# A decoder layer on one core: what runs before row 0's first scores, what is cleared where, and the order of the long stage

## The chip, the cores and the metric

The kernel runs on one core of one Trainium2 chip. The metric is the device time of one execution in microseconds, median of three runs. The profile and its trace come from one execution.

## The reference, cut to what matters

Eight batch rows go through one layer. `x` is (8, 256, 128), `ctx_1024` is (8, 1601, 128), all float32.

```python
# per row of x (256 x 128), 16 heads of 8, 4 query branches (64 query heads)
q = x @ W_Q + b_Q;  k = x @ W_K + b_K;  v = x @ W_V + b_V      # k, v shared by the branches
q, k = rope(q), rope(k)
w = softplus(q.k / sqrt(8) / sqrt(max(sum(k*k), 1e-6)));  w = causal(w)
w = w * sigmoid(SCALE * w);  w = where(w < sink, 0, w)
out = (w @ v + sink * v_null) / (sum(w) + sink + 1e-6)
x1 = layernorm(x + mean over branches of (out @ W_O[branch] + W_O_bias[branch]))
# cross attention on 1601 context rows, 16 query heads, 8 key heads, quantised inputs, ternary weights
q = bit_linear(x1, wq);  k, v = bit_linear(ctx, wk), bit_linear(ctx, wv)
o = softmax(q.k / sqrt(8)) @ v;  o = layernorm(o) * gamma + beta;  x2 = layernorm(x1 + bit_linear(o, wo))
# one shared expert and 8 routed ones (top 1), swiglu, hidden size 256
out = layernorm(x2 + shared(x2) + routed(x2 * score))
```

`bit_linear` rounds a weight to -1, 0 or 1 by the mean of its absolute values, so the three ternary weights are made once, on the chip, before row 0 uses them.

## The kernel before, in words

**Once.** The queue of SP issues 27 loads of weights and tables (`once`, L309), and then waits for `setup_done`. DVE waits until all 27 have landed, then runs a chain of 41 linked steps: memsets to zero of the whole tiles V1, V2, KS1, QS1, KS2, QS2 and CIN (L1229), two memsets to one of three rows each in KS2 (L1232), two casts of the identity, the ones in V1 and V2, memsets of the eight PSUM banks (L1239), the sums for the ternary weights, the ternary weights themselves, and the products of sinks and biases. PE makes one product and three transposes for the ternary weights in between. DVE's last copy (L1269) raises `setup_done`. PE, ACT, POOL and SP all wait for it before row 0.

**Row 0's own start.** SP loads XIN and the context CIN. `rotate_inputs(0, k)` for k = 0 to 7 then passes PE and DVE in turn: transposes of the inputs, keys with rotation, values, key norms, and four branches of queries. POOL adds the bias of the output projection (`add_bias`), finishes each branch (`rotate_queries`, L530), then splits the queries into three bf16 parts (`split_queries`, L446 to L449), then the keys into two f16 parts (`split_keys`, L455 to L457). SP's `stack_stage1` waits for the query parts, writes them to HBM (L337), reads them back into QS1 in the layout that PE needs (L342, 4 loads); then it waits for the key parts and does the same (L346, L351) into KS1. PE's first scores (L864) wait for both.

**Every row i.** Three stages follow one another on PE. `attention1(i)`: scores of row i (L864), softplus and silu on ACT (L623, L639), causal mask on POOL, threshold on DVE (L1402), values (L925), with the experts of row i-3 in between. `between(i)`, the long stage: its order is the list `BETWEEN`, which PE, DVE and ACT each walk, taking their own part of each step. `m` is one product and one reduction for the row maxima of row i-1's cross attention (L1037, L1486); `s` is two units of the softmax of row i-2 (L1048, L688); `x0` to `x7` (PE) and `x1d` to `x7d` (DVE) are the projections of row i+1; `n1` to `n4`, `p1` and `p2` make the cross queries of row i; `av0` to `av2`, `copy`, `nat`, `norm`, `ctxT` and `y1` end row i's first attention; `up7`, `h7`, `up8`, `h8`, `down8`, `ln3` and `out3` end row i-3. There are 11 `m` and 11 `s`. Each early `m` uses the one bank pair ZP and so waits until DVE has read the `m` before it. `maxima_and_softmax2(i)` is the rest of the maxima and softmax units, with the context's projection at the places in `C_AT`.

**SP's queue** is one list in order for all rows: per row `load_x`, `store` of row i-3, `write_queries2` (needs `p2`), `stack_stage1` of row i+1, `stack_stage2`, `spread_queries2`, the next context (L320, L322), and the maxima. A wait there holds all that stands behind it. In row 0 no `m` or `s` exists, in row 1 no `s`, in row 7 no `x`.

Of the kernel before, what the change touches and what calls it, by code (L numbers as in the profile page):

```python
# [21 lines left out]
F16 = mybir.dt.float16  # L22
BF16 = mybir.dt.bfloat16
ALU = mybir.AluOpType
# [56 lines left out]
C_LAG = 2  # L81
HALF_AT = MX_EARLY + 26


N_WEIGHTS = 27
# [25 lines left out]
    eps_added=1, dve_setup=41,  # L111
# [35 lines left out]
def build(nc, x, ctx_t, wqA, wqB, wkA, wkB, wv, bqA, bqB, bkA, bkB, bv, sinks, vnull, wo, wob,  # L147
          w2q, w2kv, w2o, gamma, beta, gate_w, ffn_g, ffn_u, ffn_d, rope_cos, rope_sin, heads, ident, out):
    ctx = ExitStack()
    with ctx:  # L150
# [6 lines left out]
        sem = {n: ctx.enter_context(nc.semaphore("s_" + n)) for n in PER}  # L157
        weights_in = ctx.enter_context(nc.semaphore("weights_in"))
        pool_setup = ctx.enter_context(nc.semaphore("pool_setup"))
# [137 lines left out]
        def _(sp):  # L297
            once = [(identF[:], ident), (WQA[:], wqA), (WQB[:], wqB), (WKA[:], wkA), (WKB[:], wkB),
                    (WV[:], wv), (BQA[:], bqA), (BQB[:], bqB), (BKA[:], bkA), (BKB[:], bkB),
                    (BV[:], bv.partition_broadcast(P)), (HEADS[:], heads), (COS[:], rope_cos), (SIN[:], rope_sin),  # L300
                    (SINKS[:], sinks.partition_broadcast(P)),
                    (SV[:].rearrange("p h d -> p (h d)"), vnull.partition_broadcast(P)),
                    (WO[:], wo), (PR2_[:, 0:BR * P], wob.partition_broadcast(P)),
                    (W2[:, 0, :], w2q), (W2[:, 1, :], w2kv), (W2[:, 2, :], w2o),
                    (GAM[:], gamma.partition_broadcast(P)), (BET[:], beta.partition_broadcast(P)),
                    (GW[:], gate_w), (FG[:], ffn_g), (FU[:], ffn_u), (FD[:], ffn_d)]
            assert len(once) == N_WEIGHTS
# [26 lines left out]
            def stack_stage1(b):  # L334

                sp.wait_ge(sem["qparts"], at("qparts", b, 1))
                sp.dma_start(q_scr.rearrange("n p t -> p n t"),  # L337
                             QABC[:].rearrange("p n h b t -> p n (h b t)")).then_inc(sem["qscr"], 16)
                sp.wait_ge(sem["qscr"], at("qscr", b, 16))
                for r in range(2):  # L340
                    for row in (64 * r, 64 * r + 24):
                        sp.dma_start(QS1[row:row + 24, :, :], parts_of(q_scr, r, slice(0, 3))  # L342
                                     ).then_inc(sem["qstack"], 16)

                sp.wait_ge(sem["kparts"], at("kparts", b, 1))
# [51 lines left out]
            load_x(0)  # L397
            load_context(0)
            sp.sem_inc(sem["out_free"], 1)
            stack_stage1(0)  # L400
            for i in range(B + 3):
# [9 lines left out]
                if i + 1 < B:  # L411
                    stack_stage1(i + 1)
# [11 lines left out]
        def _(pool):  # L424
# [6 lines left out]
            pool.memset(NHALF[:], -0.5).then_inc(pool_setup, 1)  # L431
            roots = {"n": 0}
# [163 lines left out]
        def _(act):  # L596
# [159 lines left out]
            act.wait_ge(setup_done, 1)  # L756
# [19 lines left out]
        def _(pe):  # L776
# [7 lines left out]
            pe.wait_ge(pool_setup, 4)  # L784
            pe.wait_ge(abs_ready, 4)
            pe.matmul(MISC[:, 0:4], ONES[:], ABS[:], start=True, stop=True).then_inc(abs_sums, 1)
            pe.wait_ge(ternary, 1)
            transposes(MISC[:].bitcast(BF16), [W2N[:, i, :] for i in range(3)], identB[:]).then_inc(ternary_T, 1)
            pe.wait_ge(setup_done, 1)
# [431 lines left out]
        def _(dve):  # L1221

            dve.wait_ge(weights_in, 16 * N_WEIGHTS)
            dve.wait_ge(pool_setup, 4)
            setup = Chain(dve, sem, "dve_setup", 0)
            for dst, value in ((ABS, 0.0),
                               (V1, 0.0), (V2, 0.0), (KS1, 0.0), (QS1, 0.0), (KS2, 0.0), (QS2, 0.0),
                               (CIN, 0.0)):
                setup(dve.memset(dst[:], value))  # L1229
            for r in range(2):  # L1230

                setup(dve.memset(KS2[64 * r + M_ROW:64 * r + M_ROW + 3, :, :, :], 1.0))  # L1232
            setup(dve.tensor_copy(identB[:], identF[:]))
            setup(dve.tensor_copy(identH[:], identF[:]))
            setup(dve.memset(V1[:, :, :, DH:DH + 1], 1.0))
            setup(dve.memset(V2[:, :, :, :, DH:DH + 1], 1.0))

            for v in (*Z, *S, M, ACC, MISC):
                setup(dve.memset(v[:], 0.0))  # L1239

            for col, rows, i in ((0, slice(0, P), 0), (1, slice(0, 64), 1), (2, slice(64, P), 1),
                                 (3, slice(0, P), 2)):
                dve.tensor_reduce(out=ABS[rows, col:col + 1], in_=W2[rows, i, :], axis=AX.X,
                                  op=ALU.add, apply_absolute_value=True).then_inc(abs_ready, 1)
            dve.wait_ge(abs_sums, 1)

            for col, n in ((0, P * D), (1, 64 * D), (2, 64 * D), (3, P * D)):
                setup(dve.tensor_scalar(WSC[:, col:col + 1], MISC[:, col:col + 1], 1.0 / n, 1e-5,
                                        ALU.mult, ALU.max))
            setup(dve.reciprocal(WINV[:], WSC[:]))  # L1250

            for rows, i, col in ((slice(0, P), 0, 0), (slice(0, 64), 1, 1), (slice(64, P), 1, 2),
                                 (slice(0, P), 2, 3)):
                setup(dve.tensor_scalar(W2[rows, i, :], W2[rows, i, :], WINV[rows, col:col + 1], MAGIC,
                                        ALU.mult, ALU.add))
            setup(dve.tensor_scalar(W2, W2, MAGIC, None, ALU.subtract))
            dve.tensor_scalar(W2N[:], W2, -1.0, 1.0, ALU.max, ALU.min).then_inc(ternary, 1)
            setup(dve.tensor_tensor(QC[:], WSC[:, 0:1], WSC[:, 1:2], ALU.mult))
            setup(dve.tensor_scalar(QC[:], QC[:], DH ** -0.5, None, ALU.mult))

            setup(dve.tensor_scalar(SINKS[:], SINKS[:], GATE, None, ALU.mult))
            setup(dve.tensor_scalar(SINKD[:], SINKS[:], GATE * 1e-6, None, ALU.add))
            setup(dve.tensor_tensor(SV[:], SV[:], bcast(SINKS[:], DH), ALU.mult))
            setup(dve.tensor_tensor(BMEAN[:], WOB[:, 0, :], WOB[:, 1, :], ALU.add))
            setup(dve.tensor_tensor(BMEAN[:], BMEAN[:], WOB[:, 2, :], ALU.add))
            setup(dve.tensor_tensor(BMEAN[:], BMEAN[:], WOB[:, 3, :], ALU.add))
            setup(dve.tensor_scalar(BMEAN[:], BMEAN[:], 1.0 / BR, None, ALU.mult))
            dve.wait_ge(ternary_T, 1)
            dve.tensor_copy(W2T[:].rearrange("p n d -> p (n d)"), MISC[:].bitcast(BF16)[:, 0:3 * P]  # L1269
                            ).then_inc(setup_done, 1)  # L1270
            setup.end()
# [30 lines left out]
            def quant_scales(link, stats, root, gain):  # L1302
# [7 lines left out]
                link(dve.tensor_scalar(stats[:, 7, :], stats[:, 5, :], gain, 1.0 / 127.0, ALU.mult, ALU.mult))  # L1310

# [439 lines left out]
```

## Time and profile before

| what | value |
|---|---|
| median of three runs | 1938.44 us (1921.86 to 1945.68) |
| the profiled execution | 1935.88 us, its span 1934.2 us |
| busy, share of the span | PE 69%, DVE 66%, ACT 53%, POOL 24% |
| from 0 to 92 us | DVE 49.47 us, all others under 2 us busy |
| row 0's first scores | at 155.47 us |
| first scores of row 5 | at 1226.37 us |
| the DMA | mean 30 GB/s, 57.65 MB |

Busy time counts an instruction from its start to its end; the idle time in brackets stands before it with what ended it.

### The profile page before, as it was taken

To read this page: it belongs to the slowest core of one execution; us is meant where nothing else is said; L and a number is where in the kernel's file an instruction comes from. 1 tells how busy PE (TensorE), PEld (TensorE's weight loads), DVE (VectorE), ACT (ScalarE), POOL (GpSimd) and SP (SyncE) were. 2 spreads that over 40 slices of the span, in tenths; PEclk is the share of its full clock that TensorE was granted. 3 is DMA by queue.
4 is the path that set the end of the run, shared out by engine and by line. 5 is a ranking of instruction groups with operands and counts; after the bars stand their busy time and mean duration, and the time that the engine had idled before them with its cause. 6 is when DMAs were issued, how large, how long until landed. Compare 5 with 4: busy or idle time off the path is not lost.

```text
span 1934.2 us, 20538 instructions
## 1 busy us (share of the span) xinstructions
PE 1337.2 (69%) x7309; PEld 546.0 (28%) x7309; DVE 1282.0 (66%) x2231; ACT 1034.1 (53%) x1621; POOL 469.8 (24%) x568
## 2 busy tenths in 40 slices
PE   0025625755778688868886888688868783787778
PEld 0011211221132253224322442244225320134147
DVE  3714624787768787878787878787878783762023
ACT  0007517404847864786478647874687472563641
POOL 0023253232412432243124312431243101000000
PEclk9999755655689789978897889788978996897899
DMA  3010012012001200120012001100110001000000
GB/s 122 20 49 14 1 52 75 1 35 85 9 5 70 56 0 8 70 56 1 7 69 56 1 8 69 56 1 8 69 54 0 8 10 36 1 1 4 1 1 6
DMA packets 35398, 57.65 MB, mean 30 GB/s; under 512 B 2984, under 2 KB 27056, under 8 KB 33376
## 3 DMA queue, kind: packets, MB, share of 16 engines
q1 hardware_dynamic: 35296, 56.35, 9.0%
q8 instruction: 57, 0.93, 0.2%
q14 instruction: 45, 0.37, 0.1%
HBM read 42.78 MB, written 13.57 MB: 29 GB/s over the span
## 4 chain that ended last, share of the span: by engine, by line
PE 38%; DVE 20%; ACT 8%; issue 6%; POOL 2%; DMA 1%; SPq 0%; ACTq 0%; POOLq 0%; DVEq 0%
PE ZMA L1061 10%; PE S L1048 7%; DVE PRB L1402 6%; PE S L988 5%; DVE PRB L1486 4%; ACT PRB L688 4%; PE MISC L1015 2%; PE ZMA L925 2%; PE ZP L1037 2%; PE ZMA L781 2%; ACT PRB L623 2%; PE MISC L781 2%; PE ZMA L1037 1%; PE S L982 1%; DMA m_scr<-MT 1%
## 5 line engine op out<-in xcount | busy, mean ns | idle before, releaser
L688 ACT ACTIVATE PRB<-S 128x512 f32<-128x512 f32 (+1 forms) x832 | 454.1, 595 | 272.1 <-PE S L1048 270.5
L1402 DVE SCALAR_TENSOR_TENSOR PRB<-PRB,SINKS 128x384 f32<-128x384 f32 x512 | 314.6, 682 | 140.8 <-ACT PRB L639 140.5
L1486 DVE TENSOR_REDUCE PRB<-ZP 128x2 f32<-128x802 f32 x296 | 292.6, 989 | 133.6 <-PE ZP L1037 133.1
L1048 PE MATMUL S<-QS,KS 64*128 64x512 bf16 (+1 forms) x832 | 263.9, 410 | 113.3 <-ACT PRB L688 71.2
L511 POOL TENSOR_SCALAR_AFFINE_SELECT PRB<-PRB 128x512 f32<-128x512 f32 x256 | 183.0, 748 | 261.5 <-ACT PRB L623 261.4
L1486 DVE TENSOR_REDUCE PRB<-ZMA 128x2 f32<-128x802 f32 x216 | 213.4, 988 | 44.5 <-PE ZMA L1037 44.2
L1061 PE MATMUL ZMA<-PRB,V 128*9 128x512 f32 (+1 forms) x1664 | 234.2, 640 | 0.0
L864 PE MATMUL ZP<-QS,KS 64*128 64x512 bf16 x256 | 126.1, 551 | 133.0 <-DMA KS<-k_scr 68.0
L623 ACT ACTIVATE PRB<-ZP 128x512 f32<-128x512 f32 x256 | 142.3, 625 | 102.0 <-PE ZP L864 93.1
L639 ACT ACTIVATE PRB<-PRB 128x1536 f32<-128x1536 f32 x128 | 181.3, 1473 | 0.3
L1048 PEld LDWEIGHTS S<-QS,KS 64*128 64x128 f16 (+1 forms) x832 | 65.8, 96 | 309.9 <-ACT PRB L688 256.9
L1037 PE MATMUL ZP<-KS,QS 64*128 64x401 f16 x592 | 125.2, 373 | 29.5 <-DVE PRB L1486 28.6
L666 ACT ACTIVATE PR<-S 128x512 f32<-128x512 f32 x72 | 42.7, 594 | 157.1 <-PE S L988 157.1
L925 PE MATMUL ZMA<-PRB,V 128*9 128x512 f32 x768 | 116.8, 728 | 4.5 <-DVE PR L1449 4.5
L504 POOL TENSOR_TENSOR LST<-LST,NHALF 128x2 f32<-128x2 f32 x24 | 16.7, 696 | 377.6 <-DVE LST L1279 377.6
L1037 PE MATMUL ZMA<-KS,QS 64*128 64x401 f16 x432 | 87.4, 363 | 19.8 <-DVE PRB L1486 19.8
L1562 DVE TENSOR_TENSOR PR<-S,PR 128x512 f32<-128x512 f32 x72 | 49.5, 688 | 67.5 <-PE S L988 45.5
L781 PE MATMUL ZMA<-identF,PR 128*128 128x128 f32 x320 | 60.2, 335 | 42.0 <-DVE PR L1431 33.1
L623 ACT ACTIVATE PRB<-ZMA 128x512 f32<-128x512 f32 x128 | 82.0, 641 | 9.4 <-PE ZP L864 9.2
L864 PEld LDWEIGHTS ZP<-QS,KS 64*128 64x128 f16 x256 | 22.7, 100 | 217.0 <-ACT PRB L623 137.0
L988 PE MATMUL S<-XE,FG 128*128 128x256 f32 x256 | 74.3, 416 | 7.7 <-ACT PR L666 7.7
L1015 PE MATMUL MISC<-FD,PR 128*128 128x128 f32 x576 | 78.4, 280 | 0.0
(236 smaller groups left out, 1793.6 us busy)
## 6 DMA issues: line engine op xcount, KB each, us to landing
QS<-q_scr SPq DMA_DIRECT2D x32, 384.0 KB
CIN<-in_ctx_t SPq DMA_DIRECT2D x8, 768.0 KB
q_scr<-PRB SPq DMA_DIRECT2D x8, 768.0 KB, 3.5
KS<-k_scr SPq DMA_DIRECT2D x16, 312.0 KB
k_scr<-KT SPq DMA_DIRECT2D x8, 416.0 KB, 3.8
KS<-k_scr SPq DMA_DIRECT2D x16, 208.0 KB
KS<-k_scr SPq DMA_DIRECT2D x32, 96.0 KB
KS<-k_scr SPq DMA_DIRECT2D x16, 104.0 KB
```

Of the source, the lines that this page charges most:

```text
L511: last = pool.affine_select(out=v, in_=v, compare_op=ALU.is_ge, fill=0.0, base=0, pattern=[[0, BR], [1, P]], channel_multiplier=-1)
L623: act.activation(PRB[:, (u // 3) % 8, u % 3, :, :].rearrange("p b t -> p (b t)"), Z[u % 3][:], ACT.Softplus, scale=ZSCALE).then_inc(sem["z ...
L639: act.activation(v, v, ACT.Silu, scale=GATE).then_inc(sem["gated"], 1)
L688: act.activation(PR2[0:n, u % 8, :], S[u % 2][0:n, :], ACT.Exp).then_inc(sem["sexp"], 1)
L864: last = pe.matmul(Z[u % 3][:], KS1[half(h % 2), h // 2, ts(keys)], QS1[half(h % 2), h // 2, queries * 512:(queries + 1) * 512], start=Tru ...
L925: last = pe.matmul((M, ACC, ACC)[j][c:c + DH + 1, :], V1[:, (0, 0, 1)[j], h, :], PRB[:, h % 8, j, :, :].rearrange("p b t -> p (b t)"), sta ...
L988: last = pe.matmul(dst[:, c * T:(c + 1) * T], w[:, e, ts(c)], XE[:, e - 1, :] if e else X2T[:], start=True, stop=True)
L1037: last = pe.matmul(bank2[:, r, 0:MCOLS], QS2[half(r), b % 2, n, g, ts(t)], KS2[half(r), b % 2, n, CHUNKS[c]:CHUNKS[c] + MCOLS], start=True ...
L1048: pe.matmul(S[u % 2][0:n, :], KS2[half(kv % 2), b % 2, kv // 2, n4 * P:n4 * P + n], QS2[half(kv % 2), b % 2, kv // 2, :, :].rearrange("p g ...
L1061: last = pe.matmul(ACC[32 * c:32 * c + DH + 1, :], V2[0:n, b % 3, n4, 4 * q + c, :], PR2[0:n, (4 * g4 + c) % 8, :], start=n4 == 0, stop=n4 ...
L1402: ins = dve.scalar_tensor_tensor(out=v, in0=v, scalar=SINKS[:, NH * br + h:NH * br + h + 1], in1=v, op0=ALU.is_ge, op1=ALU.mult)
L1486: dve.tensor_reduce(out=MPAIR.rearrange("p t (r x) c -> p t r x c", r=2)[:, t, :, 2 * n + g, c], in_=bank2[:, :, 0:MCOLS], axis=AX.X, op=A ...
```

## The change

SP issues x first, then 14 of the 27 loads (`first`, on their own semaphore), then the other 13. It waits for POOL's clears only before the context, and for KS1 and QS1 before the stacks; in row 0 keys are stacked ahead of queries, in later rows in the order of before. `load_x` of a later row waits for the bias sum of the row before. POOL and DVE clear without waiting for any load. The clears of V1 and V2 as a whole are gone, of CIN only the last block is cleared, KS2 as a whole is not cleared: in each half the 32 rows from row 32 are filled with ones, written as 32-bit words. DVE waits for its own clears, the first 14 loads and POOL's clears, then does row 0's projections; the rest of the setup (`prepare`, 22 steps) follows them. ACT no longer waits for `setup_done`, PE waits for it behind row 0's projections, POOL behind row 0's splits. `BETWEEN` has the same 61 steps in another order; one place in `C_AT` moves from 29 to 28.

```diff
-BETWEEN = ("up7", "m", "av0", "x0", "av1", "h7", "m", "av2", "x1", "up8", "exp", "copy", "x1d", "m", "nat", "x2", "norm", "h8", "m", "ctxT", "x2d", "down8", "m", "ln3", "s", "y1", "x3", "s", "n1", "s", "m", "s", "x3d", "s", "x4", "n2", "xb", "m", "keys", "x4d", "s", "n3", "x5", "x5d", "m", "p1", "n4", "m", "out3", "x6", "s", "p2", "x6d", "s", "x7", "m", "s", "s", "x7d", "m", "s")
+BETWEEN = ("m", "x0", "up7", "av0", "m", "h7", "av1", "x1", "m", "av2", "up8", "exp", "copy", "h8", "nat", "x1d", "norm", "down8", "x2", "m", "ctxT", "s", "ln3", "x2d", "m", "y1", "s", "x3", "s", "n1", "x3d", "m", "x4", "n2", "s", "m", "s", "s", "keys", "x4d", "s", "x5", "n3", "xb", "m", "p1", "s", "x5d", "n4", "m", "x6", "x6d", "s", "m", "x7", "x7d", "s", "m", "s", "p2", "out3")
-C_AT = {MX_EARLY + k: c for k, c in ((7, 3), (10, 4), (13, 5), (16, 6), (19, 7), (22, 8), (29, 9), (32, 10))}
+C_AT = {MX_EARLY + k: c for k, c in ((7, 3), (10, 4), (13, 5), (16, 6), (19, 7), (22, 8), (28, 9), (32, 10))}
+POOL_SETUP = 10
+ONES16 = 0x3C003C00
-N_WEIGHTS = 27
+N_FIRST, N_WEIGHTS = 14, 13
+N_BANKS = 8
...
+            first = [(identF[:], ident), (WKA[:], wkA), (WKB[:], wkB), (BKA[:], bkA), (BKB[:], bkB),
+                     (COS[:], rope_cos), (SIN[:], rope_sin), (WV[:], wv), (BV[:], bv.partition_broadcast(P)),
+                     (HEADS[:], heads), (WQA[:], wqA), (WQB[:], wqB), (BQA[:], bqA), (BQB[:], bqB)]
...
-            for dst, src in once:
-                sp.dma_start(dst, src).then_inc(weights_in, 16)
-            sp.wait_ge(setup_done, 1)
             def load_x(b):
+                if b:
+                    sp.wait_ge(sem["xb"], at("xb", b - 1, 1))
...
             load_x(0)
+            for dst, src in first:
+                sp.dma_start(dst, src).then_inc(first_in, 16)
+            for dst, src in once:
+                sp.dma_start(dst, src).then_inc(weights_in, 16)
+            sp.wait_ge(pool_setup, POOL_SETUP)
             load_context(0)
             sp.sem_inc(sem["out_free"], 1)
-            stack_stage1(0)
+            sp.wait_ge(stage1_clear, 2)
+            stack_keys1(0)
+            stack_queries1(0)
...
             pool.memset(NHALF[:], -0.5).then_inc(pool_setup, 1)
+            pool.memset(V1[:, :, :, DH:DH + 1], 1.0).then_inc(pool_setup, 1)
+            pool.memset(V2[:, :, :, :, DH:DH + 1], 1.0).then_inc(pool_setup, 1)
+            pool.memset(CIN[:, NT - 1, :], 0.0).then_inc(pool_setup, 1)
+            for r in range(2):
+                pool.wait_ge(pool_setup, 7 + r)
+                pool.memset(KS2[64 * r + M_ROW:64 * r + 64, :, :, :].bitcast(U32), ONES16).then_inc(pool_setup, 1)
+            pool.wait_ge(pool_setup, 9)
+            pool.memset(QS2[:], 0.0).then_inc(pool_setup, 1)
+            pool.wait_ge(pool_setup, POOL_SETUP)
...
+            rotate_queries(0, 0)
+            split_keys(0)
+            for br in range(1, BR):
+                rotate_queries(0, br)
+            split_queries(0)
             pool.wait_ge(setup_done, 1)
             add_bias(0)
-            for br in range(BR):
-                rotate_queries(0, br)
-            split_queries(0)
-            split_keys(0)
...
-            act.wait_ge(setup_done, 1)
             act.preload_act_table_set("natural_log_exp_and_others")
...
+            pe.wait_ge(first_in, 16 * N_FIRST)
+            pe.wait_ge(banks_clear, N_BANKS)
             for k in range(8):
                 rotate_inputs(0, k)
+            ternary_weights()
...
-            dve.wait_ge(weights_in, 16 * N_WEIGHTS)
-            dve.wait_ge(pool_setup, 4)
...
+            banks = (Z[2], *S, MISC, Z[0], Z[1], M, ACC)
+            for v in banks:
+                dve.memset(v[:], 0.0).then_inc(banks_clear, 1)
+            for v in (KS1, QS1):
+                dve.memset(v[:], 0.0).then_inc(stage1_clear, 1)
+            dve.wait_ge(banks_clear, N_BANKS)
+            dve.wait_ge(stage1_clear, 2)
+            dve.wait_ge(first_in, 16 * N_FIRST)
+            dve.wait_ge(pool_setup, POOL_SETUP)
...
             for k in range(8):
                 rotate_inputs(0, k)
+            prepare()
```

`prepare()` holds the steps from the identity's casts to the last copy in the order of before, without the memsets of tiles and banks, behind a wait for the 13 later loads. `ternary_weights()` holds PE's product, transposes and waits of before.

## Rows read from the trace of the kernel before

**Rows 1.** The span; stretches: us, busy PE PEld DVE ACT POOL, clock, DMA, GB/s.

```profile
span 1934.2 us, 20538 instructions
...
0.00:92.00 92.00, 1.06 (x5) 0.74 (x5) 49.47 (x47) 1.28 (x1) 0.64 (x8) 1.00 0.20 67
...
114.00:155.50 41.50, 0.03 (x1) 0.04 (x2) 0.00 (x0) 0.00 (x0) 8.30 (x8) 1.00 0.19 73
...
1048.00:1243.00 195.00, 159.03 (x914) 67.25 (x915) 156.97 (x275) 128.45 (x204) 59.02 (x70) 0.86 0.10 33
```

**Rows 2.** DVE in order of time, 0 to 92 us: start, duration, instruction, [idle before].

```profile
26.70 0.06 DVE L1229 MEMSET ABS<- 128x4 f32 x1 [26.70 <-DMA FD<-in_ffn_d]
...
32.35 3.47 DVE L1229 MEMSET QS<- 128x4096 uint32 x1 [0.92 <-DVE KS L1229]
...
63.81 11.15 DVE L1232 MEMSET KS<- 3x13312 f16 x1 [2.83 <-issue]
...
81.20 0.48 DVE L1239 MEMSET MISC<- 128x512 f32 x1 [0.18 <-DVE ZMA L1239]
...
89.29 0.36 DVE L1269 COPY W2T<-MISC 128x384 bf16<-128x384 bf16 x1
```

**Rows 3.** SP's issues in order of time; then one row of the DMA issues.

```profile
7.40 0.43 SPq L309 DMA_DIRECT2D SINKS<-in_sinks  x1
...
WQB<-in_wqB SPq DMA_DIRECT2D x1, 256.0 KB, 3.0
```

**Rows 4.** POOL's instructions by shape over the whole run: busy, mean ns, idle.

```profile
L493 POOL MEMSET QS<- 3x2048 bf16 x16 | 28.8, 1798 | 1.6 <-POOL MP L475 0.4
...
L447 POOL TENSOR_TENSOR PRB<-PRB 128x1024 f32<-128x1024 f32 x8 | 21.6, 2697 | 0.6
...
L426 POOL MEMSET ONES<- 128x128 f32 x1 | 0.2, 204 | 0.3 <-POOLq L1741 0.3
```

**Rows 5.** All engines in order of time, row 0's projections.

```profile
92.04 0.66 PE L781 MATMUL ZMA<-identF,XIN 128*128 128x128 f32 x2 [4.90 <-DMA XIN<-in_x]
...
95.28 0.48 DVE L1321 SCALAR_TENSOR_TENSOR KR<-ZMA,BKA,COS 128x256 f32<-128x256 f32 x1 [5.63 <-PE ZMA L801]
...
113.52 0.72 POOL L530 TENSOR_TENSOR PRB<-PRB,XE 128x256 f32<-128x256 f32 x1 [2.45 <-DVE XE L1321]
...
115.42 2.12 POOL L447 TENSOR_TENSOR PRB<-PRB 128x1024 f32<-128x1024 f32 x1
```

**Rows 6.** All engines in order of time, from row 0's parts to its attention.

```profile
120.87 0.39 SPq L337 DMA_DIRECT2D q_scr<-PRB  x1
...
124.45 3.00 SPq L342 DMA_DIRECT2D QS<-q_scr  x4
127.49 0.43 SPq L346 DMA_DIRECT2D k_scr<-KHL  x1
147.54 2.88 SPq L351 DMA_DIRECT2D KS<-k_scr  x4
...
155.47 1.03 PE L864 MATMUL ZP<-QS,KS 64*128 64x512 bf16 x2 [43.07 <-DMA KS<-k_scr]
```

**Rows 7.** DVE in order of time: row 0's first threshold.

```profile
164.92 8.55 DVE L1402 SCALAR_TENSOR_TENSOR PRB<-PRB,SINKS 128x384 f32<-128x384 f32 x16 [51.48 <-ACT PRB L639]
```

**Rows 8.** PE, DVE and SP in order of time, from row 4's long stage to row 5's start.

```profile
1138.20 0.70 PE L816 MATMUL ZMA<-XT,WQA 128*128 128x256 f32 x2 [0.80 <-DVE XE L1321]
...
1148.89 1.22 PE L816 MATMUL ZMA<-XT,WQA 128*128 128x256 f32 x2
...
1151.45 0.99 DVE L1486 TENSOR_REDUCE PRB<-ZP 128x2 f32<-128x802 f32 x1 [5.47 <-PE ZP L1037]
...
1147.20 0.36 SPq L371 DMA_DIRECT2D q_scr<-XE  x1
1170.34 0.36 SPq L337 DMA_DIRECT2D q_scr<-PRB  x1
...
1231.16 17.49 SPq L322 DMA_DIRECT2D CIN<-in_ctx_t  x1
```

More of the change, by code:

```diff
@@ L22 @@
 F16 = mybir.dt.float16
+U32 = mybir.dt.uint32
 BF16 = mybir.dt.bfloat16
@@ L110 @@
     pool_q=3, pool_k=2, pool_kn=1,
-    eps_added=1, dve_setup=41,
+    eps_added=1, dve_setup=22,
 )
@@ L157, in build @@
         sem = {n: ctx.enter_context(nc.semaphore("s_" + n)) for n in PER}
+        first_in = ctx.enter_context(nc.semaphore("first_in"))
         weights_in = ctx.enter_context(nc.semaphore("weights_in"))
+        stage1_clear = ctx.enter_context(nc.semaphore("stage1_clear"))
+        banks_clear = ctx.enter_context(nc.semaphore("banks_clear"))
         pool_setup = ctx.enter_context(nc.semaphore("pool_setup"))
@@ L332, in parts_of, with stack_queries1 @@
                 return scratch.rearrange("i (r d n) t -> r i d (n t)", r=2, d=DH)[r][parts]
-            def stack_stage1(b):
+            def stack_queries1(b):
                 sp.wait_ge(sem["qparts"], at("qparts", b, 1))
@@ L343, in stack_stage1, with stack_keys1 @@
                                      ).then_inc(sem["qstack"], 16)
+            def stack_keys1(b):
                 sp.wait_ge(sem["kparts"], at("kparts", b, 1))
@@ L411, in _ @@
                 if i + 1 < B:
-                    stack_stage1(i + 1)
+                    stack_queries1(i + 1)
+                    stack_keys1(i + 1)
                 if i < B:
@@ L782, in transposes, with ternary_weights @@
                 return last
[L784 to L789, printed above, removed]
+            def ternary_weights():
+                pe.wait_ge(pool_setup, POOL_SETUP)
+                pe.wait_ge(abs_ready, 4)
+                pe.matmul(MISC[:, 0:4], ONES[:], ABS[:], start=True, stop=True).then_inc(abs_sums, 1)
+                pe.wait_ge(ternary, 1)
+                transposes(MISC[:].bitcast(BF16), [W2N[:, i, :] for i in range(3)], identB[:]).then_inc(ternary_T, 1)
+                pe.wait_ge(setup_done, 1)
             def rotate_inputs(b, k):
@@ L1221, in _ @@
         def _(dve):
-            dve.wait_ge(weights_in, 16 * N_WEIGHTS)
-            dve.wait_ge(pool_setup, 4)
[L1225 to L1270, printed above, removed]
@@ L1271, in _ @@
-            setup.end()
+            banks = (Z[2], *S, MISC, Z[0], Z[1], M, ACC)
[7 more added lines that the diff above has]
+            dve.wait_ge(pool_setup, POOL_SETUP)
             def norm_stats(link, src, stats, var_ready, BA=BA):
@@ L1310, in quant_scales, with prepare @@
                 link(dve.tensor_scalar(stats[:, 7, :], stats[:, 5, :], gain, 1.0 / 127.0, ALU.mult, ALU.mult))
+            def prepare():
+                dve.wait_ge(weights_in, 16 * N_WEIGHTS)
+                setup = Chain(dve, sem, "dve_setup", 0)
+                setup(dve.memset(ABS[:], 0.0))
+                setup(dve.tensor_copy(identB[:], identF[:]))
+                setup(dve.tensor_copy(identH[:], identF[:]))
+                for col, rows, i in ((0, slice(0, P), 0), (1, slice(0, 64), 1), (2, slice(64, P), 1),
+                                     (3, slice(0, P), 2)):
+                    dve.tensor_reduce(out=ABS[rows, col:col + 1], in_=W2[rows, i, :], axis=AX.X,
+                                      op=ALU.add, apply_absolute_value=True).then_inc(abs_ready, 1)
+                dve.wait_ge(abs_sums, 1)
+                for col, n in ((0, P * D), (1, 64 * D), (2, 64 * D), (3, P * D)):
+                    setup(dve.tensor_scalar(WSC[:, col:col + 1], MISC[:, col:col + 1], 1.0 / n, 1e-5,
+                                            ALU.mult, ALU.max))
+                setup(dve.reciprocal(WINV[:], WSC[:]))
+                for rows, i, col in ((slice(0, P), 0, 0), (slice(0, 64), 1, 1), (slice(64, P), 1, 2),
+                                     (slice(0, P), 2, 3)):
+                    setup(dve.tensor_scalar(W2[rows, i, :], W2[rows, i, :], WINV[rows, col:col + 1], MAGIC,
+                                            ALU.mult, ALU.add))
+                setup(dve.tensor_scalar(W2, W2, MAGIC, None, ALU.subtract))
+                dve.tensor_scalar(W2N[:], W2, -1.0, 1.0, ALU.max, ALU.min).then_inc(ternary, 1)
+                setup(dve.tensor_tensor(QC[:], WSC[:, 0:1], WSC[:, 1:2], ALU.mult))
+                setup(dve.tensor_scalar(QC[:], QC[:], DH ** -0.5, None, ALU.mult))
+                setup(dve.tensor_scalar(SINKS[:], SINKS[:], GATE, None, ALU.mult))
+                setup(dve.tensor_scalar(SINKD[:], SINKS[:], GATE * 1e-6, None, ALU.add))
+                setup(dve.tensor_tensor(SV[:], SV[:], bcast(SINKS[:], DH), ALU.mult))
+                setup(dve.tensor_tensor(BMEAN[:], WOB[:, 0, :], WOB[:, 1, :], ALU.add))
+                setup(dve.tensor_tensor(BMEAN[:], BMEAN[:], WOB[:, 2, :], ALU.add))
+                setup(dve.tensor_tensor(BMEAN[:], BMEAN[:], WOB[:, 3, :], ALU.add))
+                setup(dve.tensor_scalar(BMEAN[:], BMEAN[:], 1.0 / BR, None, ALU.mult))
+                dve.wait_ge(ternary_T, 1)
+                dve.tensor_copy(W2T[:].rearrange("p n d -> p (n d)"), MISC[:].bitcast(BF16)[:, 0:3 * P]
+                                ).then_inc(setup_done, 1)
+                setup.end()
```

9 lines of the change are left out of this document (3 added, 6 removed).

## The prediction

> **What bounds the kernel now.** I read the stretches first [rows 1]. From 0 to 92 us DVE is the only engine at work (49.47 us busy, the others 0.64 to 1.28), and from 114 to 155.5 us no engine but POOL does anything (8.30 us): this is DMA time. From then on rows follow each other at some 195 us each, with PE at 159 and DVE at 157 of them busy, so a later row is bound by PE and DVE in turns. What ends earlier in front of row 0's first scores therefore moves the whole run, and nothing after it can take it back but the rows themselves.
>
> The setup's parts show in DVE's order of time [rows 2]: it sits until 26.70 us for the last load, clears until 81.7, and reaches the copy that lets everybody go at 89.29 + 0.36. Row 0's projections start on PE at 92.04, on DVE at 95.28, and POOL finishes the fourth branch at 113.52 + 0.72 = 114.24 [rows 5]. Then one line of waits [rows 6]: query parts at 120.87, their write until 124.45, the read into QS1 beside the small key write until 147.54, the read into KS1 until 155.47, when PE starts. The key write was issued at 127.49 and had landed only at 147.54: it stood behind QS1's loads.
>
> **Part 1: the wait for loads and the clears.** DVE's projections now need four things.
> Its own clears: a bank costs 0.48 + 0.18 = 0.66, eight of them 5.3; QS1 3.47 + 0.92 = 4.39, KS1 with a quarter of its words 1.1 [rows 2]. With a start at about 0.8 they end at 11.6. The 11.15 us fills of three rows leave DVE, and so do the big ones.
> The first loads: x and 14 others are 15 issues; the 15th of before left at 7.40 and took 0.43, and a 256 KB load landed 3.0 after its issue [rows 3], so 10.8. PE then needs 95.28 - 92.04 = 3.2 until DVE has something to read [rows 5]: 14.0.
> POOL's clears: the trace has no such large fill on POOL. Nearest are the fills of 2048 elements at 1.798 and of 128 at 0.204 [rows 4], which give 0.83 ns per element and 0.1 fixed. 6656 words in each half cost 5.62, two 11.25; QS2 as 4096 bf16 elements 3.50; V2's 312, CIN's 128 and V1's 32 together 0.7; small ones and links 1.6. Sum 17.0 us. The lower bound is 14.0, where PE would decide; the upper takes POOL's rate for two inputs, 2.12 for 1024 elements [rows 5], 2.07 ns each, and 17408 elements more slowly by 1.24 ns are +21.6. I take 17.0, as both fills in the rows are of the same operation.
> So DVE starts at 17.0 instead of 95.28: **-78.3**.
>
> That POOL's fill of 2048 bf16 zeros took 1.798, at its rate for one element and not for two, is what the QS2 term rests on. The Trainium skill (VectorE: DVE Perf Modes, "Zero memsets can be issued as uint32 (trn2)") says that a Vector-engine memset of 2-byte zeros can be issued in 4-byte words; were POOL's QS2 treated so, the term would be 1.8 and the start 15.3. POOL's row in this trace is still typed bf16, so I leave it.
>
> **Part 2: from DVE's start to the scores.** Before, this was 155.47 - 95.28 = 60.2. Keys go first now. POOL's key split has three steps on a quarter of the queries' elements; by 2.12 for 1024 [rows 5] they take some 2 together, and fit into the 2.45 that POOL waits in front of a branch [rows 5], so the queries aren't later. The key parts are then ready some 28 us after the start of the run, their write and read (3.6 and 155.47 - 147.54 = 7.9) end at about 40, and the query parts come at 17.0 + 120.87 - 95.28 = 42.6. KS1's read leaves the path: **-7.9**. The query chain stays: 3.6 for the write (120.87 to 124.45), 23.1 for QS1 (124.45 to 147.54, an upper bound as the key write is in it; by how much can't be seen, so I keep it).
> The later setup runs on DVE beside POOL's query split. Over the run the step L447 takes 2.70 [rows 4], where DVE stands still it takes 2.12 [rows 5]: **+0.6**. The Trainium skill (SBUF — State Buffer, "Who interferes with whom") says that DVE with two SBUF inputs, or in a two-port mode, and GpSimd hold one shared port pair for a whole instruction. That speaks against this change, as nothing ran beside the split before; by it the split could lose up to the sum of such DVE steps, about 2.6 as an estimate from that page, and the memsets on the two engines at the start would not disturb each other. The 0.6 is this trace's.
> What was done ahead and now comes behind is covered: `prepare` starts 18 us after DVE's start, at about 35.5, the last loads have landed by about 27, and from 81.7 to 89.65 its steps took 8.0 with the sums [rows 2], plus two casts; it ends at 45, where the first scores stand at 69.9 and the first threshold 164.92 - 155.47 = 9.5 later [rows 6, 7]. It would cost something only if it were over 30 us late. The bias sum on POOL waits with it and is needed in row 0's long stage.
> Row 0 starts at 69.9 instead of 155.5: **-85.6**.
> SP's queue: 28 issues at some 0.5 each (the 15th left at 7.40) end at about 14, then it waits for POOL, 17.0, then come the two context loads. The issue of the second one held SP for 17.49 in row 5 [rows 8]; in the worst case keys wait until 34.5 and are issued for reading at 41, still ahead of the query parts at 42.6 to 43.2. Cost nothing; without that cover up to 7.9.
>
> **Part 3: the order.** It holds the same work. What it can change is waits. The largest in the long stage of before: DVE idle for 5.47 in front of an `m` [rows 8], while PE worked through x6, s, p2, s and x7; PE was then at the lower of its two levels (the same product took 1.22 at 1148.89 and 0.70 at 1138.20), so half of it was clock. In the new list an `m` stands in front of x6, between x6 and x7, and p2 moves behind everything, which shortens that hole, but PE itself was busy through it and has no less to do. The first `m` in front of `up7` gives DVE its reduction as soon as it is through with `norm`. Bounds: all of the 5.47 saved, or as much lost, in each of seven rows that hold `m`: -38 to +38. I take a quarter of it in rows 2 to 6, 1.3 each, 1.0 in row 1 and 0.7 in row 0, where x7 no longer waits behind p2: **-8**, as PE's busy share of 159 in 195 leaves little. `out3` and `p2` last make SP's store and `write_queries2` later by 5 to 8, and both stand ahead of the next query stack there; before, `write_queries2` was issued at 1147.20 and the query stack at 1170.34 [rows 8], so 23 are free and it costs nothing.
>
> **Sum:** -78.3 - 7.9 + 0.6 - 8 = -93.6. The profiled execution took 1935.88, so 1842. It stands 2.6 under the median of the three, which spread over 24; I make no step for it. A difference of 2% is about what a measurement of this kernel tells from none.
>
> **The forecast**, 0.60: 1842, its own range 1827 to 1857 (start of DVE 14 to 20, port 0.6 to 3, order -15 to 0).
> **POOL's fills are slow**, 0.08: they become the start, at 38.6: 1864. For it: 32 partitions of a reinterpreted tile, a form the trace lacks. Against: two fills of one rate.
> **The first loads aren't first**, 0.08, the change then doing less than it says: 27 loads share the 16 DMA engines, and if the first fourteen are through only with the last, at 26.7, DVE starts at 29.9: +12.9, 1855. Against: the 3.0 of a load in the middle of that queue.
> **The order wins more**, 0.12: the whole 5.47 in seven rows, 1850 - 38 = 1812.
> **The order loses**, 0.08: 5.47 in seven rows, 1850 + 38 = 1888.
> **The order loses much**, 0.04, the case that could end slower than before: in every `m` PE stands until DVE has read the last one, 11 times 0.99 [rows 8], 10.9 a row: 1850 + 76 = 1926. It turns into a loss from 12.2 a row, and into one of over 2% from 18.1. For it: the first `m` is in front of experts and values that DVE's next steps need. Against: the same eleven are spaced more evenly than before.
> With the two losing orders and the far half of the winning one left out, the range is 1812 to 1868. Faster by over 2% means under 1900: 0.95; within 2% 0.04; slower 0.01.
>
> **What would show it.** Step by step in the new trace: DVE's first rotation at 17 with POOL's last fill just before it; a KS fill on POOL of 5.6; the key stack's read ahead of the query stack's; first scores at 70 and QS1's load as what ends PE's wait; the first threshold 9.5 later with `prepare` long done; from the first scores to the end of the span 1934.2 - 155.5 = 1778.7 less 8. Wrong I'd be if a fill on POOL takes over 10, if PE's first scores come later than 90, or if rows 2 to 6 take over 197 or under 190 each.

## The result

The changed kernel takes 1832.3 us in the median of four runs (1817.5 to 1835.4), the kernel before 1940.6 in the four beside it; the ratio is 0.944, its interval 0.937 to 0.951. That is 108 us less, where 94 were forecast, and inside the range. Single runs of either kernel spread over some 20 us, so kernels below are compared by their ratio to the runs of before on the same chip. The profiled execution of the changed kernel was the shortest, 1817.46 with a span of 1815.7; against the span of before [rows 1] it is 118.5 shorter, some 10 more than the medians differ by.

First, the start of the changed kernel, all engines in order of time: start, duration, instruction, what ended the wait. It answers to [rows 2], [rows 3] and [rows 5].

```profile
2.08 11.34 POOL L453 MEMSET KS<- 32x6656 uint32 x2
...
7.16 3.47 DVE L1257 MEMSET QS<- 128x4096 uint32 x1 [0.80 <-issue]
...
10.68 0.69 PE L806 MATMUL ZMA<-identF,XIN 128*128 128x128 f32 x2 [10.68 <-DMA BQB<-in_bqB]
...
13.47 3.52 POOL L455 MEMSET QS<- 128x4096 bf16 x1
...
17.02 0.38 SPq L326 DMA_DIRECT2D CIN<-in_ctx_t  x1
17.24 0.48 DVE L1351 SCALAR_TENSOR_TENSOR KR<-ZMA,BKA,COS 128x256 f32<-128x256 f32 x1 [6.61 <-POOL QS L455]
17.44 5.77 SPq L328 DMA_DIRECT2D CIN<-in_ctx_t  x1
```

POOL fills KS2 in 11.34 for both halves and QS2 in 3.52, to 16.99, and both DVE and SP go then. DVE had finished its own clears at 10.63, PE's transposes started at 10.68 when the first loads had landed, and the load of the last weight no longer stands in front of row 0's projections. DVE's first rotation is at 17.24 instead of 95.28.

Then the path from the parts to the first scores, SP and PE in order of time, against [rows 6]:

```profile
28.73 0.40 SPq L354 DMA_DIRECT2D k_scr<-KHL  x1
30.59 3.00 SPq L359 DMA_DIRECT2D KS<-k_scr  x4
42.88 0.38 SPq L343 DMA_DIRECT2D q_scr<-PRB  x1
46.46 2.87 SPq L348 DMA_DIRECT2D QS<-q_scr  x4
...
69.08 1.01 PE L891 MATMUL ZP<-QS,KS 64*128 64x512 bf16 x2 [24.47 <-DMA QS<-q_scr]
```

The keys are written at 28.73 and read at 30.59, long before the query parts at 42.88. PE now waits for QS1 and for nothing behind it. First scores are at 69.08 instead of 155.47: 86.4 of the gain is there. Of that, some 2 us can be chance: in a second kernel with the start of before (the order alone, below) DVE had the last load at 23.99 instead of 26.70 and first scores were at 153.48. The rest, 32.1 in this profile and 22 by the medians, comes after them.

The rest lies in the rows. Counted from row 0 at 155.47, the first scores at 1031.82 are those of row 5 and those at 1226.37 of row 6, so what the sections ahead of this one call row 4's long stage is row 5's. A row from its first scores to those of the next is cut here at two points: the end of the last threshold, and the first `m` into the second bank pair, which ends the long stage. The columns are those of the stretches in [rows 1]: stretch, length, busy time of PE, weight loads, DVE, ACT, POOL, granted clock, DMA share, GB/s. Row 5 of the kernel before:

```profile
1031.80:1113.50 81.70, 63.80 (x298) 33.58 (x297) 70.48 (x134) 61.84 (x83) 34.23 (x43) 0.77 0.12 31
1113.50:1156.00 42.50, 36.01 (x210) 17.89 (x210) 30.47 (x69) 17.40 (x32) 8.05 (x13) 0.88 0.03 8
1156.00:1226.40 70.40, 59.11 (x412) 15.66 (x409) 55.62 (x73) 48.77 (x88) 16.79 (x15) 0.95 0.14 50
```

and rows 4 and 5 of the changed kernel:

```profile
741.80:825.60 83.80, 65.75 (x299) 34.88 (x298) 70.55 (x135) 62.12 (x83) 34.23 (x43) 0.76 0.11 31
825.60:860.80 35.20, 31.86 (x211) 16.80 (x209) 29.70 (x69) 16.79 (x32) 7.97 (x13) 1.00 0.00 0
860.80:932.10 71.30, 59.73 (x411) 15.11 (x408) 55.52 (x74) 49.26 (x89) 16.77 (x15) 0.95 0.15 55
932.10:1014.60 82.50, 64.86 (x299) 34.23 (x298) 70.92 (x134) 62.05 (x83) 34.16 (x43) 0.75 0.11 31
1014.60:1049.80 35.20, 31.86 (x211) 16.87 (x209) 29.68 (x69) 16.80 (x32) 7.97 (x13) 1.00 0.01 1
1049.80:1118.30 68.50, 56.99 (x411) 14.95 (x407) 55.56 (x74) 49.28 (x89) 16.48 (x15) 1.00 0.15 56
```

The long stage shrank from 42.5 to 35.2. PE was granted 0.88 of its clock in it before, 1.00 after, and its busy time fell from 36.01 to 31.86 for the same products. So 4.2 of the 7.3 is PE's own time at the clock, and 3.1 is waits that went. Ended at the start of that first product, 0.4 earlier than in the lines above, the stage takes 34.8 in each of rows 3 to 6 of the changed kernel, and 41.2 to 42.1 in those of the kernel before. PE's fall to the lower level shows in row 5 before, where one product (L1037, L1064 in the changed kernel) goes from 0.34 to 0.52; first the kernel before, then the changed one near the same `m`:

```profile
1139.27 0.34 PE L1037 MATMUL ZP<-KS,QS 64*128 64x401 f16 x2
1140.48 0.28 PE L781 MATMUL MISC<-identB,XE 128*128 128x128 bf16 x2 [0.87 <-DVE XE L1475]
1141.24 0.39 PE L960 MATMUL ZMA<-W2T,XE 128*128 128x128 bf16 x2 [0.48 <-ACT XE L655]
1142.30 0.52 PE L1037 MATMUL ZP<-KS,QS 64*128 64x401 f16 x2 [0.66 <-DVE PRB L1486]
```

```profile
1043.02 0.34 PE L1064 MATMUL ZP<-KS,QS 64*128 64x401 f16 x2
1043.29 0.70 PE L843 MATMUL ZMA<-XT,WQA 128*128 128x256 f32 x2
```

DVE lost little of its work (30.47 to 29.70) and nearly all of its big hole: where it had idled for 5.47 [rows 8], the longest wait in front of an `m` from n4 on is now 0.57:

```profile
1043.40 0.99 DVE L1516 TENSOR_REDUCE PRB<-ZP 128x2 f32<-128x802 f32 x1 [0.32 <-PE ZP L1064]
...
1045.38 0.98 DVE L1516 TENSOR_REDUCE PRB<-ZP 128x2 f32<-128x802 f32 x1
...
1048.27 0.99 DVE L1516 TENSOR_REDUCE PRB<-ZP 128x2 f32<-128x802 f32 x1 [0.57 <-PE ZP L1064]
```

Part of this is given back. In row 4 the last stretch took 71.3 at clock 0.95 and in row 5 68.5 at 1.00, against 70.4 before, and the first stretch is 1 to 2 longer at 0.75 to 0.76 instead of 0.77. So a row went from 194.5 to 190.3 in row 4 and from 194.6 to 186.2 in row 5. Rows 3 to 6 from first scores to first scores, with three kernels of the next section:

| kernel | row 3 | row 4 | row 5 | row 6 |
|---|---|---|---|---|
| before | 193.7 | 194.5 | 194.6 | 194.6 |
| the changed kernel with the old order | 193.5 | 188.7 | 193.6 | 192.1 |
| the new order alone | 191.0 | 190.2 | 186.2 | 185.3 |
| the changed kernel | 191.0 | 190.3 | 186.2 | 185.9 |
| the changed kernel with both stages' stacks split | 190.8 | 191.0 | 191.1 | 191.2 |

Over a whole row the clock does less than in the long stage. In row 4 PE was busy for 157.31 us after and 158.88 before, so waits are 2.7 of the 4.3; only in rows of 186 is it mostly PE's own time (153.72 in row 5, 5.2 of the 8.3). In the table the new order gives rows of 185 to 191, the old one of 189 to 195. The last kernel has the new order, took 1834.7 us and had four rows of 191, and three of the four runs of the changed kernel took 1831 to 1835; the trace is of the fourth. So rows of 186 are not in every execution, and the 22 by the medians is the fairer figure for what follows the start.

### The profile page after: what moved, and what is told of

Its sections match the earlier page's. It is cut to its first block, busy times and chain, and to the rows that moved or that the text cites. A ratio compares the mean times of both kernels' runs of the same rounds, so it can differ in the third digit from the quotient of the medians.

```text
span 1815.7 us, 20538 instructions
## 1 busy us (share of the span) xinstructions
PE 1322.6 (73%) x7309; PEld 541.4 (30%) x7309; DVE 1247.5 (69%) x2222; ACT 1034.2 (57%) x1621; POOL 484.5 (27%) x574
## 4 chain that ended last, share of the span: by engine, by line
PE 41%; DVE 20%; ACT 9%; issue 6%; POOL 2%; DMA 1%; SPq 0%; ACTq 0%; POOLq 0%; DVEq 0%
PE ZMA L1088 11%; PE S L1075 7%; DVE PRB L1432 6%; PE S L1015 6%; ACT PRB L714 4%; DVE PRB L1516 4%; PE ZMA L952 2%; PE MISC L1042 2%; PE ZP L1064 2%; ACT PRB L649 2%; PE ZMA L806 2%; PE ZMA L1064 1%; PE S L1009 1%; PE MISC L806 1%; DMA m_scr<-MT 1%
## 5 line engine op out<-in xcount | busy, mean ns | idle before, releaser
L1064 PE MATMUL ZP<-KS,QS 64*128 64x401 f16 x592 | 125.8, 371 | 25.1 <-DVE PRB L1516 24.5
L1064 PE MATMUL ZMA<-KS,QS 64*128 64x401 f16 x432 | 87.8, 366 | 17.3 <-DVE PRB L1516 17.2
L1042 PEld LDWEIGHTS MISC<-FD,PR 128*128 128x128 f32 x576 | 78.0, 199 | 7.4 <-issue 3.8
```

The source lines that it names most:

```text
L1064: last = pe.matmul(bank2[:, r, 0:MCOLS], QS2[half(r), b % 2, n, g, ts(t)], KS2[half(r), b % 2, n, CHUNKS[c]:CHUNKS[c] + MCOLS], start=True ...
```

## The experiments

The theory was that two parts add up: the start, worth 86, and the order, worth more than forecast. The rivals were that the order is worth little and all else came from the start, and that the fast rows were a state of the clock that any order gets.

**Each part alone.** The changed kernel with the old order:

```diff
-BETWEEN = ("m", "x0", "up7", ...      # C_AT (28, 9)
+BETWEEN = ("up7", "m", "av0", ...     # C_AT (29, 9)
```

> The changed kernel with the old order of the long stage (BETWEEN and C_AT of before). Theory A, the two parts of the change add up and the order is worth more than forecast: first scores still at 69, then the rows of before (193.7 to 194.6 us each from row 3 on), in all the median of before less 86: about 1854, 22 slower than the changed kernel. Theory B, the order is worth the forecast 8 and the rest of the 108 gained came from the start: about 1840. Theory C, the fast rows of 186 us in the profile of after were only a state of TensorE's clock that any order can get: rows of 186 to 190 here too, and a time within 5 of the changed kernel's 1832.

Measured: ratio 0.957 (0.947 to 0.967), median 1855.5. And the kernel before with the new order alone (the same two lines the other way):

> The kernel before with the new order of the long stage alone. Theory A: first scores at 155.5 as before, rows 3 to 6 shorter by 3 to 8 us each, together 20 to 32 less than before: 1909 to 1921. Theory B: 8 less, 1933. Theory C: rows as before, within 5 of 1940.

Measured: ratio 0.985 (0.977 to 0.994), median 1901.2, with the runs of before at 1927. The interval leaves out 1, though not 2%. The product 0.957 x 0.985 is 0.943, and the whole change gave 0.944: the parts add up. The start alone is 4.3% of the time, some 83 us (63 to 102); the order alone 1.5%, some 28 (13 to 45). An order worth 8 us falls by the second run; the first alone would allow it, as its interval takes in the 0.948 that goes with 1840. Theory C falls for the long stage: in rows 3 to 6 it takes 39.6 to 41.5 with the old order (to the first product, as above) and 34.8 in every row with the new one. It holds in part for the whole row, whose clock varies under either order: the old one had a row of 188.7 too.

**What sets the start.** Two variants, one execution of each, read by the trace. Five executions of other kernels with the changed kernel's start had first scores between 69.2 and 69.4, the changed kernel 69.1, so that a difference of 1 us counts. In the first, SP stacks queries ahead of keys in row 0:

```diff
-            stack_keys1(0)
-            stack_queries1(0)
+            stack_queries1(0)
+            stack_keys1(0)
```

> The changed kernel, but in row 0 SP stacks queries ahead of keys, as before. By the forecast the read into KS1 is back on the path: the key write lands only behind QS1's loads, and first scores come 7.9 later, at 77.0 instead of 69.1. Rival: the key write was held back only because keys were split after the queries; with key parts ready at 28.7 it still waits in SP's queue for the query parts at 42.9, so it can't win anything; a rival that SP's order doesn't matter would leave first scores at 69.

```profile
42.93 0.40 SPq L343 DMA_DIRECT2D q_scr<-PRB  x1
46.52 3.00 SPq L348 DMA_DIRECT2D QS<-q_scr  x4
49.56 0.43 SPq L354 DMA_DIRECT2D k_scr<-KHL  x1
69.59 2.89 SPq L359 DMA_DIRECT2D KS<-k_scr  x4
...
77.47 1.01 PE L891 MATMUL ZP<-QS,KS 64*128 64x512 bf16 x2 [32.87 <-DMA KS<-k_scr]
```

First scores at 77.47, 8.4 later. The key write landed 20 us after its issue, as in [rows 6]: keys that had been ready since about 28.7 stood behind the queries in SP's queue and then behind their loads. In the second, DVE waits for POOL only in `prepare`:

```diff
             dve.wait_ge(first_in, 16 * N_FIRST)
-            dve.wait_ge(pool_setup, POOL_SETUP)
...
                 dve.wait_ge(weights_in, 16 * N_WEIGHTS)
+                dve.wait_ge(pool_setup, POOL_SETUP)
```

> The changed kernel, but DVE waits for POOL's fills at the head of prepare() instead of ahead of row 0's projections. If POOL's fills are what sets DVE's start (17.24), DVE starts when PE's first product ends, at about 14.0, and first scores come 3.2 earlier, at 65.9. Rival: POOL's own rotation and splits wait behind its fills anyway and DVE's earlier start is lost there; but POOL's first branch comes 8.8 after DVE's start, so nothing of it should be lost. Were the first loads the bound, the start would stay at 17.2.

```profile
14.08 0.48 DVE L1351 SCALAR_TENSOR_TENSOR KR<-ZMA,BKA,COS 128x256 f32<-128x256 f32 x1 [3.45 <-PE ZMA L828]
...
66.16 1.01 PE L891 MATMUL ZP<-QS,KS 64*128 64x512 bf16 x2 [24.70 <-DMA QS<-q_scr]
```

DVE starts at 14.08, when PE's first key products end, and first scores are at 66.16, 2.9 earlier. So POOL's fills set the start of the changed kernel; without that wait it would be PE, 3 us earlier.

**Which part of the order.** `p2` and `out3` back to where they were, the rest new:

```diff
-"m", "x6", "x6d", "s", "m", "x7", "x7d", "s", "m", "s", "p2", "out3"
+"m", "out3", "x6", "p2", "x6d", "s", "m", "x7", "x7d", "s", "m", "s"
```

> The changed kernel with out3 put back in front of x6 and p2 back between x6 and x6d, all other steps in the new order. Theory A: what shortened the rows is where the m stand (one in front of up7, one between x6 and x7), and p2 and out3 are worth under 0.5 us a row: within 5 of the changed kernel's 1832. Theory B: p2 out of the way of x7 is most of the 3.5 us by which the rows at equal clock became shorter: rows 3 to 6 back at about 194, some 1850.

Measured: ratio 0.948 (0.938 to 0.959), median 1837.3. The long stage of row 5, same columns:

```profile
1012.40:1049.30 36.90, 32.12 (x211) 16.76 (x209) 29.97 (x69) 17.22 (x32) 8.02 (x13) 1.00 0.03 10
```

1.7 longer than 35.2 at the same clock, and as much in rows 3, 4 and 6: more than theory A's 0.5, far less than B's 3.5. In the total it can't be told from nothing. The old order with only these two last:

```diff
-... "m", "out3", "x6", "s", "p2", "x6d", "s", "x7", "m", "s", "s", "x7d", "m", "s"
+... "m", "x6", "s", "x6d", "s", "x7", "m", "s", "s", "x7d", "m", "s", "p2", "out3"
```

> The changed kernel with the old order, but p2 and out3 as its last two steps. Theory A: as with the old order, about 1855, rows of 189 to 194. Theory B: most of the way to the changed kernel, 1835 to 1840.

Neither theory: ratio 0.970 (0.961 to 0.980), 1876.9, some 20 slower than the old order itself. Its long stage in row 5:

```profile
1031.00:1076.60 45.60, 39.39 (x210) 18.31 (x210) 29.98 (x69) 17.05 (x32) 8.05 (x13) 0.79 0.00 1
```

The same work took 45.6 at a granted clock of 0.79, PE busy 39.39. Why PE falls to the lower level more often in this order the runs don't show. The interval touches that of the old order (0.947 to 0.967), so the 20 us are likely rather than sure. The stage points the same way: 4.3 over the old order's 41.3 in row 5, 1.6 to 2.1 more in rows 3, 4 and 6, in one profile each. The same move of `p2` and `out3` shortened the stage by 1.7 in the new order and lengthened it in the old one.

Then the new order cut in two behind `ctxT`. New head and old tail:

> The changed kernel with the new order up to ctxT (down8 with it) and the old order behind it. Theory A, read from the traces of before and after: up to the end of n4 both orders take the same (29.0 and 28.5 us from the end of the last threshold), and from there to x7d the new one is 6.2 shorter, so the tail carries the gain: with the old tail rows of 188 to 195 and about 1855. Theory B, the m and x0 in front of up7 start everything earlier: about 1835.

Old head and new tail (21 steps from one order, the other 40 from the other, `down8` once; `C_AT` goes with the tail):

> The changed kernel with the old order up to ctxT, then down8 and the new order. Theory A: about the changed kernel, 1832, within 5. Theory B: about the old order's 1855.

Measured: new head 0.957 (0.948 to 0.966), 1841.2; new tail 0.947 (0.939 to 0.954), 1827.0. The long stages of row 5, first with the new head, then with the new tail:

```profile
1023.30:1064.70 41.40, 34.99 (x209) 17.52 (x209) 30.40 (x68) 17.03 (x32) 8.05 (x13) 0.92 0.03 9
```

```profile
1008.00:1043.30 35.30, 31.41 (x210) 16.68 (x210) 29.71 (x69) 17.05 (x32) 7.97 (x13) 1.00 0.01 1
```

With the old tail the stage is 41.4 at clock 0.92, with the new one 35.3 at 1.00, whatever the head; to the first product it is 39.7 to 41.1 in rows 3 to 6, and 34.9 in each. The ratios stand with those of the old order (0.957) and of the whole change (0.944), but their intervals overlap, so the stage's rows carry the verdict: the gain is in the tail, behind `ctxT`; the `m` and `x0` in front of `up7` bring nothing that can be measured.

**What now holds the start.** Of the 69 us, 23 are QS1's load, from its issue to the first scores. Its loads have a source whose outermost part is three. Split by it:

```diff
-sp.dma_start(QS1[row:row + 24, :, :], parts_of(q_scr, r, slice(0, 3))).then_inc(sem["qstack"], 16)
+for i in range(3):
+    sp.dma_start(QS1[row + 8 * i:row + 8 * i + 8, :, :], parts_of(q_scr, r, i)).then_inc(sem["qstack"], 16)
```

and KS1 likewise.

> The changed kernel; each of the loads of QS1 and KS1, whose source has an outermost part of three, is issued as three loads of 8 partitions. Theory: QS1's 96 packets of 16 KB at 0.61 us each go over three of the 16 DMA engines (96 x 0.61 / 3 = 19.5 us, the DMA share being 0.2); by part they go over more, at eight 7.3, while SP issues 12 for 5.5 instead of 3.0. First scores come at about 56 instead of 69; rows 1 and 2, which also wait for these stacks, gain some 13 each at most: 1795 to 1810. Rival: HBM or the 16 KB rows set the pace, not the number of engines: first scores at 69 to 72 and 1832 or more.

The stretch in the middle of QS1's load and the first scores, in the changed kernel and then with the split:

```profile
54.00:58.00 4.00, 0.00 (x0) 0.00 (x0) 0.00 (x0) 0.00 (x0) 0.00 (x0) 1.00 0.17 74
```

```profile
54.00:58.00 4.00, 0.00 (x0) 0.00 (x0) 0.00 (x0) 0.00 (x0) 0.00 (x0) 1.00 0.51 78
...
68.84 1.01 PE L893 MATMUL ZP<-QS,KS 64*128 64x512 bf16 x2 [24.23 <-DMA QS<-q_scr]
```

The DMA share went from 0.17 to 0.51 of 16 engines, so from about three to eight, and the rate stayed at 74 and 78 GB/s: first scores at 68.84 instead of 56. The rival held at the first scores, and the time is the same: ratio 0.946 (0.936 to 0.956), 1821.1. The Trainium skill (DMA: Bandwidth & Descriptors, "Why a DMA increments its semaphore by 16 and not by 1") says that the number of engines follows from the outermost sizes of the two patterns; the shares agree with three and eight. The second stage's stacks split too:

> As the one before, and the loads of KS2 and QS2 issued by part too. If these also stand on three engines, SP's wait of 5.8 to 17.5 us at the context's second load shrinks and the maxima's transfers get through sooner, above all the one before row 6's softmax: 5 to 20 less than the split of the first stage alone. Rival: these loads are hidden, and 12 more issues a row of 0.45 us change nothing: equal within 5.

Ratio 0.947 (0.939 to 0.954), 1824.9: the same. SP's longest wait at the context's second load shrank, from 17.9 to 12.7, and that was worth nothing that can be measured. First scores were at 70.99, though row 0's stacks are those of the run before with 68.84: with split loads they vary by 2 us. Two more versions aim at QS1; both have DVE's late wait and the split stacks. The first issues its loads by turns to the lower and upper 64 partitions:

```diff
-for r in range(2): for row in (64 * r, 64 * r + 24): for i in range(3):
+for off in (0, 24): for i in range(3): for r in range(2):   # row = 64 * r + off
```

> DVE's late wait, the first stage's stacks split by part, and QS1's twelve loads issued by turns to the lower and the upper 64 partitions. With the split alone the DMA share rose from 0.2 to 0.5 at the same 80 GB/s, each 16 KB packet taking 1.8 instead of 0.61 us. Theory P, the eight partitions that a load writes are what limits it: neighbouring loads now reach other partitions and overlap, QS1 lands earlier than the 20 us, first scores at 57 to 63. Rival H, HBM's side (the same three parts read twice) or the queue's order limits: 66, which is 3 less than the split alone by DVE's start, and some 1818 to 1829 in all.

The second lets ACT issue the six upper ones of row 0:

```diff
             root_keys(0)
+            act.wait_ge(sem["qscr"], 16)
+            for row in (64, 88):
+                for i in range(3):
+                    act.dma_start(QS1[row + 8 * i:row + 8 * i + 8, :, :], ...).then_inc(sem["qstack"], 16)
```

> DVE's late wait and the split stacks, and in row 0 the six loads of QS1 for the upper 64 partitions issued from ACT's queue beside SP's six. Theory P: two queues feed the same eight engines, whose packets go to two sets of partitions at once; QS1's load falls from 20 to some 12, first scores at about 57. Rival H: the rate stays at 80 GB/s, first scores at 66. In either case only row 0 changes; the total is 1832 less what first scores gain.

```profile
58.00:62.00 4.00, 0.00 (x0) 0.00 (x0) 0.00 (x0) 0.00 (x0) 0.00 (x0) 1.00 0.50 66
...
69.55 1.01 PE L894 MATMUL ZP<-QS,KS 64*128 64x512 bf16 x2 [27.82 <-DMA QS<-q_scr]
```

```profile
58.00:62.00 4.00, 0.00 (x0) 0.00 (x0) 0.00 (x0) 0.00 (x0) 0.00 (x0) 1.00 0.50 66
...
69.88 1.01 PE L899 MATMUL ZP<-QS,KS 64*128 64x512 bf16 x2 [28.38 <-DMA QS<-q_scr]
```

Neither theory's first scores came: 57 to 63 or 66 were expected, 69.55 and 69.88 measured, with 66 GB/s in this stretch, less than before. QS1's load, from issue to first scores, took 26.0 and 26.5 instead of 22.8 with the late wait alone, so the 3 us of DVE's earlier start were lost again. The ratios are 0.941 (0.930 to 0.952; it rests on the two shorter of four runs, and the median of all four gives 0.951) and 0.950 (0.944 to 0.956). Two sets of partitions or two queues at once did not raise the rate. The Trainium skill (SBUF — State Buffer, "Can I just issue two DMAs to hit both halves?") says that two such transfers serialise; these two runs agree with it. What sets the rate, the side that reads the scratch or the few partitions that are written, wasn't separated and stays open.

None of these versions beats the changed kernel by more than the intervals. The late wait alone is 2.9 better at the first scores, which is too little to show in the total.

## Why the prediction was right, and where it was not

**DVE's start, right.** Forecast 17.0, measured 17.24, with the terms as forecast: 5.67 a half for 5.62, QS2 3.52 for 3.50, the first loads' landing 10.68 for 10.8, PE's arm 14.08 for 14.0 (with the late wait). V2's ones took 0.65 where 0.36 were counted. The rivals of slow fills and of late first loads fall with it.

**Keys first, right.** 7.9 forecast, 8.4 measured by undoing it. SP's wait at the context's second load was 5.77 of the 17.49 allowed for (measured in row 6, which the prediction calls row 5).

**The port, other than forecast, at no cost.** POOL's query split took 2.12 for L472, as before, not 2.70. The loser was DVE:

```profile
39.20 4.06 DVE L1323 TENSOR_SCALAR PR<-PR,WINV 128x128 f32<-128x128 f32 x4
```

These four steps took 1.24 in the kernel before, where POOL stood still. The Trainium skill (SBUF — State Buffer, "Who interferes with whom") says that whoever issues first has the shared pair for the whole instruction and the other is blocked; the trace agrees, with DVE as the one that lost, though no run took POOL's steps away to test it. The 0.6 on the path was not there, and `prepare` had over 20 us of cover: its last copy ended at 47.12, first scores are at 69.08.

**First scores, right:** 69.9 forecast, 69.08 measured; 85.6 against 86.4.

**The order, mis-sized, the step that failed.** The term was -8, with 1.3 a row in rows 2 to 6. By the profile the rows and what follows gave 32.1, by the medians 22, by the order alone about 28. Rows 2 to 6 became 3.7, 2.7, 4.3, 8.3 and 8.7 shorter. The prediction's own sign of being wrong here was rows 2 to 6 over 197 or under 190 each, and rows 5 and 6 took 186.2 and 185.9 (row 2, at 178.3, was under 190 before the change: its "some 195 us each" holds from row 3 on, rows 0 to 2 took 145.6, 164.2 and 178.3). Two statements of that part were wrong. That PE "was busy through it and has no less to do": in the long stage its time for the same products fell by 4.2, as it was granted the upper level throughout. Over whole rows the statement was nearly right where they took 191, and wrong where they took 186. And 5.47 as the bound from both sides: it was the largest single wait, but the long stage alone gained 7.3, of which 3.1 by waits and 4.2 by PE's time at the higher clock. The quarter of 5.47 was taken because PE's busy share leaves little; but most of that hole went, and 0.57 is left. The rival of a larger gain, 1812, named the right direction, with a wait alone as its mechanism. That an `m` between x6 and x7 would help fits the tail, which carries the gain; no run moved that `m` by itself. That the first `m` in front of `up7` would help was not borne out.

**p2 and out3 last:** the total with them put back is the same within the noise, so they cost nothing as forecast; the 1.7 us of the long stage that they bring had no term of its own.

Forecast was -93.6 from one run of before, at 1935.88; the medians differ by 108.3. Nearly all of that difference of 14.7 is the order's term, 22 instead of 8.

## What to carry to other kernels

Time in front of the first dependent product, with all other engines idle, goes to the end of the run: 86 us at the first scores were some 83 in the total. Price it by single instructions and what ends each wait; here the sum held to a microsecond. An order of steps on a shared, in-order engine is not priced by the one hole that it closes: compare the granted clock and the busy time of the same work too, as a stage with fewer waits may run at the upper level (0.88 before, 1.00 after). And compare whole rows beside the stage, as part of the gain can be lost in the next one. A step that is moved is worth what the order around it makes of it, so test it in both orders.

## What of the hardware was not expected

The same long stage of row 5 ran at a granted clock from 0.79 to 1.00 with nothing changed but the order of its steps, PE busy for 39.39 to 31.86 us. In the kernel before PE waited 0.87, 0.48 and 0.66 in front of three products in a row, and the third ran at the lower level (0.52 for 0.34); in the new tail it didn't fall. Which of these waits brings the fall the runs don't show. What was gained there came back in part in other stages, so that rows of 186 and of 190 to 191 stand in one run.

A load of 1.5 MB from the scratch moved 66 to 90 GB/s in each stretch of 4 us from 54 to 66 us, in the changed kernel and the four with split loads, over three DMA engines or eight, from one queue or two.
